# A two-layer graph kernel: which adjacency tiles are held early, where flushes stand, and the bank that x1 is transposed into

**Profiler page.** The page is one execution under the profiler, slowest core; times in us unless marked ns, Lnnn a source line. Parts: engine busy times, 40 slices in busy tenths (PEclk is TensorE's granted clock), DMA queues, the critical chain, the costliest instruction groups (busy, mean ns, idle before and its releaser), DMA issues. The chain is left out here.

```text
span 1759.7 us, 25607 instructions
## 1 busy us (share of the span) xinstructions
PE 1646.7 (94%) x10264; PEld 1470.2 (84%) x10264; DVE 1071.5 (61%) x1902; ACT 757.2 (43%) x900; POOL 165.2 (9%) x202
## 2 busy tenths in 40 slices
PE   0788999999999999989999999999999999999997
PEld 0778999999999999977788888888888877888885
DVE  2333334344444455477776665566465899999997
ACT  4332322232111000035555444444344777788785
POOL 0000000000000000121211110011010011111111
PEclk9999999999999999989999999999999999999998
DMA  9999999999999876338677766576565999999994
GB/s 385 421 419 421 420 420 416 417 417 421 404 405 391 327 301 264 108 141 302 252 273 262 249 237 242 200 265 225 211 245 216 418 418 419 420 419 419 418 417 174
DMA packets 88021, 580.79 MB, mean 330 GB/s; under 512 B 10816, under 2 KB 11072, under 8 KB 22368
## 3 DMA queue, kind: packets, MB, share of 16 engines
q1 hardware_dynamic: 76320, 541.23, 77.3%
q0 software_dynamic: 11584, 37.93, 5.7%
HBM read 560.22 MB, written 18.89 MB: 329 GB/s over the span
## 5 line engine op out<-in xcount | busy, mean ns | idle before, releaser
L779 PE MATMUL acc<-high,feat_high 128*128 128x512 f32 x1336 | 530.4, 397 | 9.8 <-DVE low L901 9.7
L780 PE MATMUL acc<-low,feat_high 128*128 128x512 f32 x1336 | 525.0, 393 | 0.0
L781 PE MATMUL acc<-high,feat_low 128*128 128x512 f32 x1336 | 524.8, 393 | 0.0
L901 DVE TENSOR_TENSOR low<-own,high 128x1024 fp32r<-128x1024 f32 x330 | 389.3, 1219 | 159.7 <-ACT high L798 158.1
L798 ACT CAST high<-own 128x1024 fp32r<-128x1024 f32 x330 | 336.9, 1053 | 175.9 <-PE acc L781 156.6
L754 PE MATMUL acc<-feat,lent 128*128 128x129 f32 x2880 | 335.5, 276 | 17.7 <-issue 11.4
L754 PEld LDWEIGHTS acc<-feat,lent 128*128 128x128 f32 x2880 | 329.1, 192 | 19.8 <-issue 13.2
L779 PEld LDWEIGHTS acc<-high,feat_high 128*128 128x128 f32 x1336 | 252.9, 189 | 66.4 <-issue 13.8
L781 PEld LDWEIGHTS acc<-high,feat_low 128*128 128x128 f32 x1336 | 252.6, 189 | 55.4
L780 PEld LDWEIGHTS acc<-low,feat_high 128*128 128x128 f32 x1336 | 252.7, 189 | 52.3
L901 DVE TENSOR_TENSOR low<-lent,high 128x1024 fp32r<-128x1024 f32 x182 | 211.9, 1217 | 7.5 <-ACT high L798 5.6
(11 more groups left out here) (89 smaller groups left out, 747.6 us busy)
## 6 DMA issues: line engine op xcount, KB each, us to landing
own<-adj_tiles SPq DMA_DIRECT2D x205, 1024.0 KB, 7.3
lent<-adj_tiles SPq DMA_DIRECT2D x181, 1024.0 KB, 14.9
lent_h<-adj_tiles SPq DMA_DIRECT2D x48, 1024.0 KB, 11.4
lent<-adj_far SPq DMA_DIRECT2D x41, 1024.0 KB, 15.2
own<-adj_far SPq DMA_DIRECT2D x20, 1024.0 KB, 13.8
lent_h<-adj_far SPq DMA_DIRECT2D x17, 1024.0 KB, 13.5
x_in<-x_rows POOLq DMA_DIRECT2D x32, 256.0 KB, 7.7
x_t<-x_cols SPq DMA_DIRECT2D x16, 256.0 KB, 11.4
```

The source lines that it names most:

```text
L779: nc.tensor.matmul(bank, f_high, a_high[:, chunk], start=(u == plan.first[g] and q == 0), stop=False)
L780: nc.tensor.matmul(bank, f_high, a_low[:, chunk], start=False, stop=False)
L781: mm = nc.tensor.matmul(bank, f_low, a_high[:, chunk], start=False, stop=(u == plan.last[g] and q == Q - 1))
L901: nc.vector.tensor_tensor(low(m), raw(n)[:, half * HALF:(half + 1) * HALF], high(m).bitcast(F32), ALU.subtract).then_inc(low_ready, 1)
```

**Timings so far.**

| | before |
|---|---|
| time, median of 3 | 1761.75 us |
| the profiled execution's own time | 1761.57 us |
| span in the profile | 1759.7 us |
| PE busy | 1646.7 us (94%) |
| PE weight load busy | 1470.2 us (84%) |
| DVE busy | 1071.5 us (61%) |
| ACT busy | 757.2 us (43%) |
| POOL busy | 165.2 us (9%) |
| DMA moved | 580.79 MB, mean 330 GB/s |

**Reference program.**

```python
def layer0(x, adj, W, b):
    d = jnp.sum(adj, axis=1)
    s = 1.0 / (jnp.sqrt(d) + 1e-08)
    return (adj * s[:, None] * s[None, :]) @ (x @ W + b)

def layer1(x, adj, W, b):
    adj_hat = adj + jnp.eye(8192)
    s = 1.0 / jnp.sqrt(jnp.sum(adj_hat, axis=1))
    return jax.nn.relu((adj_hat * s[:, None] * s[None, :]) @ (x @ W) + b)

x = layernorm(x + layer0(x, adj, W0, b0))
x = layernorm(x + layer1(x, adj, W1, b1))
```

**Change tried.**

`NEAR[j]` caps the tiles held above the diagonal in column j. It goes from 3 to 2 for columns 7 and 8, from 3 to 1 for 9, from 2 to 1 for 12, and from 2 to 4 for 13; a held tile is a native visit in sweep 1, one not held a second layer in sweep 2. `FLUSH_LAG`, which places each flush in DVE's order, goes from 0.6 to 0.8. x1 is transposed into the bank `turned` instead of `mixed`, and the waits of turn0, turn1, features1 and turn_out follow. For rows with no late sums, turn0's place is one visit after the row's end instead of two. The store of early sums is sorted by the latest end among the rows up to it, and the first tile of a row's sum is counted by whether a second one follows.

```diff
--- before.py
+++ after.py
@@ -11,7 +11,7 @@
 TILE = Q * T
 HALF = TILE // 2
 HQ = Q // 2
-NEAR = [3] * 12 + [2, 2, 2, 6]
+NEAR = [3, 3, 3, 3, 3, 3, 3, 2, 2, 1, 3, 3, 1, 4, 2, 6]
 FAR_PARTS = 4
 OWN_SLOTS = 3
 H_SLOTS, LENT1_SLOTS = 4, 14
@@ -25,7 +25,7 @@
 SPILLED, NAT_AT = 9, 7
 NAT_BYTES = 16384
 PANEL_TAIL = 3
-FOLDED, SCALED, NEAR_EVERY, FLUSH_LAG = 2.0, 4.0, 1.2, 0.6
+FOLDED, SCALED, NEAR_EVERY, FLUSH_LAG = 2.0, 4.0, 1.2, 0.8
 SPLIT_LAG = 2
 SPLIT_EARLY = 3
 PREPARE = 4
@@ -173,7 +173,8 @@
         for i in reversed(range(NB)):
             end = self.last[("late0", i)] if i in self.late_rows else self.row_takes[i][-1]
             need = feature_needed[i]
-            before = self.turn0[i] = min(max(end + 2, before + TURN_EVERY), need)
+            late = i in self.late_rows
+            before = self.turn0[i] = min(max(end + (2 if late else 1), before + TURN_EVERY), need)
             self.turn1[i] = min(before + TURN1_LAG, need)
             self.features1[i] = min(self.turn1[i] + FEATURES1_LAG, need)
 
@@ -273,7 +274,7 @@
         for n, (sweep, i, j) in enumerate(self.loads):
             seen[self.slot[n]] += 1
             self.landings.append(seen[self.slot[n]])
-            first_of_more = sweep == 1 and j == i < NB - 1
+            first_of_more = sweep == 1 and j == i and any(early(i, k) for k in range(i + 1, NB))
             total += sweep == 1 and j >= i and not first_of_more
             far_total += sweep == 0
             self.summed.append(total + first_of_more)
@@ -321,7 +322,7 @@
             dve.append(((row + SCALED - 0.8, 0, 0, 0), "make_scale", i))
             dve.append(((row + SCALED - 0.8, 1, 0, 0), "features0", i))
             if i < SPILLED:
-                pool.append(((self.row_takes[i][-1] + 1, 1, 0), "store_nat", i))
+                pool.append(((max(self.row_takes[k][-1] for k in range(i + 1)) + 1, 1, i), "store_nat", i))
         for g in self.last:
             k = self.empty[g]
             (act if g[0] in ("late0", "right1") else dve).append(
@@ -699,7 +700,7 @@
                         mm.then_inc(degree_done, 1)
 
                     elif kind == "turn0":
-                        pe.wait_ge(h_ready, up(i))
+                        pe.wait_ge(x1_t_ready, up(i))
                         pe.wait_ge(sums0_ready, late[i] + 1)
                         for q in range(Q):
                             mm = nc.tensor.transpose(turned_q[:, q, :], late_t[:, q * P:(q + 1) * P], ident[:, :])
@@ -708,18 +709,21 @@
                     elif kind == "turn1":
                         if i == NB - 1:
                             pe.wait_ge(ident_ready, 1)
+                            pe.wait_ge(deg_ready, NB)
+                        else:
+                            pe.wait_ge(x1_t_ready, up(i))
+                        pe.wait_ge(x1_ready, up(i) + 1)
+                        for q in range(Q):
+                            mm = nc.tensor.transpose(turned_q[:, q, :], x1[:, q, :], ident[:, :])
+                        mm.then_inc(turn1_done, 1)
+
+                    elif kind == "features1":
+                        if i == NB - 1:
+                            pe.wait_ge(const1_landed, 32)
                             pe.wait_ge(mixed0_used, NB)
                         else:
                             pe.wait_ge(feat1_ready, up(i))
                             pe.wait_ge(own_added, up(i))
-                        pe.wait_ge(x1_ready, up(i) + 1)
-                        for q in range(Q):
-                            mm = nc.tensor.transpose(mixed_q[:, q, :], x1[:, q, :], ident[:, :])
-                        mm.then_inc(turn1_done, 1)
-
-                    elif kind == "features1":
-                        if i == NB - 1:
-                            pe.wait_ge(const1_landed, 32)
                         pe.wait_ge(x1_t_ready, up(i) + 1)
                         for q in range(Q):
                             mm = nc.tensor.matmul(mixed_q[:, q, :], x1_t[:, q * P:(q + 1) * P], w_sb[:, :],
@@ -728,7 +732,7 @@
 
                     elif kind == "turn_out":
                         if third[i] == 0:
-                            pe.wait_ge(h_ready, NB)
+                            pe.wait_ge(x1_t_ready, NB)
                         else:
                             pe.wait_ge(z_ready, 2 * third[i] - 1)
                         pe.wait_ge(y_t_ready, third[i] + 1)
@@ -847,7 +851,7 @@
                     ins.then_inc(out_ready, 1)
                 elif kind == "x1_columns":
                     act.wait_ge(turn1_done, up(i) + 1)
-                    nc.scalar.copy(x1_t[:, :], mixed[:, :]).then_inc(x1_t_ready, 1)
+                    nc.scalar.copy(x1_t[:, :], turned[:, :]).then_inc(x1_t_ready, 1)
                 elif kind == "features1_high":
                     act.wait_ge(mixed1_done, up(i) + 1)
                     if plan.feature_clear[i] > 0:
```

**Estimate beforehand.** TensorE was taken to bound the kernel through both sweeps. Counts -2.7, seam -3.6, clock -1.5 and feature waits -1 sum to -8.8 us, so 1753.0 us, range 1746 to 1761 us; faster 0.64, same 0.29, slower 0.07.

**Effect.** Run time went down by 0.88%.

The changed kernel takes 1745.3 us (median of 6 runs, 1743.12 to 1750.89) against 1761.26 us for the kernel before (6 runs, 1759.93 to 1765.92): a ratio of 0.9912, 95% interval 0.9895 to 0.9929. The interval reaches from 1743 to 1749 us, so the low end of the range lies inside it; the forecast of 1753.0 us does not. The profiled execution of the changed kernel has a span of 1742.6 us.

What follows compares the result with a forecast made beforehand.

Steps and rivals of the forecast that it cites:

- The counts: Both sweeps: three held tiles fewer save 3.56 us each, three second layers more cost 2.67 us each, in all -2.7 us.
- Later flushes I take as zero.: DVE's order: placing the flushes later was taken to change the time by zero.
- Two more visits of column 13: Waits for feat, taken as rows 14 and 15, 6.3 us: two ready visits fill part of them, about -1 us.
- The seam: Between the sweeps: the other bank removes TensorE's 5.19 us wait, earlier turns bring row 15's chain forward; -3.6 us.
- The clock: At the seam, 760 to 800 us, where the granted clock was 0.83: -1.5 us.
- The strongest way to the other side: Sweep 2: later flushes and a shared bank make TensorE wait for DVE; with added layers 1768 us; slower given 0.07.

**Why the prediction was wrong in size, and right in direction.**

The kernel got faster, as forecast, but by 16.0 us instead of 8.8 us, and 1745.3 us lies just under the range of 1746 to 1761 us. The main cause of the gain is that TensorE no longer stands waiting for DVE around rows 13 and 14 and at the seam between the sweeps, and so doesn't run at half clock behind those waits. Between 400 and 900 us its idle time fell from 19.4 to 10.1 us. The work it did at a granted clock of 0.50 in the stretches seen there fell from 19.6 to 3.2 us, of which up to half is lost time. The larger part of the gain comes from two causes that the forecast had at nothing or too small: the order of DVE's work, and the two visits that the new list puts in front of a wait.

- *The counts (three native visits of 3.56 us fewer, three layers of 2.67 us more: -2.7 us).* Right. Native matmuls went from 5696 to 5600 and split matmuls of one kind from 1336 to 1348, at unchanged rates (898 and 898 matmuls in the same 100 us, 898 and 901 in the same 200 us).
- *"Later flushes I take as zero."* This step failed, and it is the largest. With the flush lag alone put back to 0.6 the kernel took 1753.9 us, 8.6 us more (7.4 us when each kernel is taken as a ratio to the kernel before measured beside it), and TensorE had waits of 2.63 and 2.53 us with 9.9 us of work at half clock behind them. DVE works in its own order; a flush of column 12, which has to wait until TensorE has finished that visit, stood ahead of row 13's features, which TensorE needed for its next visit. I had read the two waits for features in the trace before (6.3 us) and asked only what could fill them on TensorE, not what DVE was doing in them. With 0.6 everywhere but on column 12, which moves two flushes in DVE's queue, the kernel took 1746.3 us: the whole effect but 1 us, which is inside the noise. In the kernel before, the lag alone gave 5.1 us (1757.7 against 1762.7 us).
- *Two more visits of column 13 fill part of the feature waits, -1 us.* Right mechanism for one wait, wrong rows and wrong size. The prediction took the two waits for those of rows 14 and 15; they were those of rows 13 and 14. Visits of column 13 use row 13's features, so they cannot fill the wait for these, only the one of row 14. The two visits remove the wait of row 14 in full: with column 13 back at two held tiles a wait of 4.1 us was there again, and 6.6 us at half clock. That run took 1747.7 us, 2.4 us more although it had 1.8 us less work by the counts, and its interval overlaps that of the changed kernel. With the whole old list the kernel took 1753.3 us, so the list is worth 8.0 us, 5.3 us more than its counts (7.2 and 4.5 us by the ratios).
- *The seam, -3.6 us and -1.5 us of clock.* The 5.19 us wait in front of the transpose of x1 did become 1.19 us in front of the next matmul. But with the bank and the place of turn0 put back the kernel took only 1.7 us more (1747.0 us), which its interval does not tell from nothing; with the old list the same two parts gave 4.4 us, or 2.5 us by the ratios, again inside the noise. The wait is shown to go, and its worth is smaller than forecast: with both put back, later waits for the split halves shrank from 6.7 to 3.3 us and paid part of it back.
- *The clock, 1.5 us, at the seam alone.* Mis-sized. The granted clock of 0.83 that was read for the 40 us of the seam already stands for 13.6 us at half clock, in which TensorE worked some 10.4 us, or up to 5.2 us of loss. And each of the waits of rows 13 and 14 had a stretch at half clock behind it too. In the trace before, five such stretches hold up to 9.8 us of loss, in the trace after one holds up to 1.6 us. TensorE's clock page in the Trainium skill, "TensorE: Matmul & The Clock Gate", section "HAM oscillation — how this bites in real kernels", describes a kernel whose work starts again at half rate after each wait for data. These traces agree for most waits above 2.3 us, here waits for DVE, and not for all: one of 2.53 us and one of 2.78 us were followed by the full clock. So part of the clock's share is luck.
- *The strongest way to the other side, 1768 us, by waits in sweep 2 from the shared bank.* It came only in small. From 1000 to 1200 us TensorE is busy for the whole 200 us, before and after, but over the whole kernel its waits for split halves from DVE grew from 9.7 to 12.4 us, and those between 400 and 900 us are the ones that shrank when bank and place were put back.

Step by step, from the kernel before, as ratios to it: the flush lag 0.9967, then bank and place 0.9953, then the list 0.9912, which is about 5.8, 2.5 and 7.2 us, where the forecast had 0, 5.1 and 3.7 us. The first and the last are clear of the noise, the middle one is not. That the forecast had the seam too large hid part of what it had too small. In another order the shares differ, since list, lag and seam act on the same waits. What stays open: the kernel with the old lag also showed one wait of 3.8 us for a split half near 817 us in its profiled execution, which ran 4.9 us above its median. DVE itself had stood 6.95 us there for a load of rows of x; whether that belongs to the lag or to that execution wasn't tried.

**What to carry to other kernels.**

Where two engines feed each other, read the in-order queue of the engine waited for: an item that waits for the first engine's current work must not stand ahead of the item that the first engine needs next. Price a wait of TensorE by its idle time plus what the granted clock shows behind it, and take the second part as likely, not as certain. A list of what to hold is worth more than its counts where it puts ready work, like the two visits of column 13, between a request and its first use.

**What the runs showed of the hardware.**

A wait of about 2.5 us was often enough to bring the clock down. In the kernel before, TensorE waited 2.53 us at 696 us and ran at 0.50 from about 699 us; in the kernel with the old lag, a wait of 2.63 us was followed by 6.6 us at 0.50 in which 32 native matmuls ran, which is 3.56 us of work at full clock.

It was not always enough. In the kernel with the old lag a later wait of 2.53 us was followed by the full clock, and so was one of 2.78 us in the kernel with bank and place put back (they ended at 788.4 and 787.9 us, and 788.3 to 795 us and 787.9 to 794 us ran at 1.00).

The same pair of waits could go either way: 1.19 and 1.74 us at the seam had no half clock behind them in the changed kernel (749 to 765 us at 1.00), and with the old list, where they ended at 767.4 and 770.2 us, 769.9 to 773.0 us ran at 0.50. So the length of a wait alone does not say whether half clock follows.

Behind the waits of 2.53 and 2.63 us above, the drop came 0.4 to 1 us after the wait had ended, so all of it fell on work. In the longest waits it came before the end: with the old list at 718.6 us in a wait of 4.07 us that ended at 720.9 us, in the kernel before at 771.0 us in the wait of 5.19 us that ended at 772.96 us. There part of the half clock falls on the wait and costs nothing.
